# Two-graph GNN kernel: another order of attention and last layer after the GRU, the last residual on VectorE, idle matmuls in four groups of four

### What does this kernel compute?

```python
x = _layernorm(x + _L0_gnn_ref(x, adj, L0_gnn_kernel), axis=-1)          # relu(norm(adj) @ x @ k)
x = _layernorm(x + _L1_gnn_ref(x, adj, nodemask, ...), axis=-1)          # 4 GRU layers, h -> gru(adj.T @ (h @ w), h)
x = _layernorm(x + _L2_gnn_ref(x, adj, W_pre, a_snd, a_rec), axis=-1)    # attention
x = _layernorm(x + _L3_gnn_ref(x, adj, weight, bias), axis=-1)           # degree-normalised

def _L2_gnn_ref(x, adj, W_pre, a_snd, a_rec):
    h = x @ W_pre
    logits = leaky_relu((h @ a_snd)[:, :, None] + (h @ a_rec)[:, None, :], 0.2)
    logits = where(mask, logits, neg_inf)
    att = softmax(logits, axis=1)            # over the senders
    return einsum('bsr,bru->bsu', att, h)

def _L3_gnn_ref(x, adj, weight, bias):
    d_inv = power(sum(adj, -1) + 1e-06, -0.5)
    return (d_inv[:, :, None] * adj * d_inv[:, None, :] @ x) @ weight + bias
```

### Which lines change?

The order of the calls behind the GRU is another one on each engine. VectorE takes X's first two row maxima, then Y's residual and statistics, then X's other two, then Y's four. TensorE runs Y's attention aggregation in one piece and X's last aggregation around it, and the ten idle matmuls that stood ahead of `att_bcast(Y)` become four groups of four, in other places. VectorE copies X's attention aggregate out of PSUM, where ScalarE did so. In the last layer TensorE no longer adds residual and bias: VectorE computes `x3b` = `xs` * degree + scaled bias, and adds it to the result of `l3_lin` on the way into the statistics. The diagonal matrices of ScalarE go.

```diff
         x2 = per_graph("x2", [P, NT, C])
         y = per_graph("y", [P, NT, C])
         xs = per_graph("xs", [P, NT, C])
-        diag3 = per_graph("diag3", [P, NT, P])
+        x3b = per_graph("x3b", [P, NT, C])
         bias3s = per_graph("bias3s", [P, NT, C])
         xo = per_graph("xo", [P, NT, C])
...
         x_agg, x_lin, y_agg, y_lin = (b_agg, b_lin), (b_t, b_u), (b_r, b_xn), (b_z, b_hn)
         agg_banks = {"l0": ((b_agg, b_z), (b_agg, b_u)), "att": (x_agg, y_agg), "l3": (x_agg, y_agg)}
         lin_banks = {"l0": ((b_xn, b_hn), (b_lin, b_agg)), "att": (x_lin, y_lin), "l3": (x_lin, y_lin)}
-        back_banks, es_bank = (x_agg, y_agg), (b_t, b_z)
+        back_banks, es_bank = (x_agg, y_agg), (b_hn, b_z)
         a_in = [[sem(f"a_in_{s}{t}") for t in range(NT)] for s in "xy"]
...
         r_ready, z_ready, n_ready = sem("r_ready"), sem("z_ready"), sem("n_ready")
         pre_n_ready, h_ready = sem("pre_n_ready"), sem("h_ready")
         mask_ready, diag_turned, at_restored = sem("mask_ready"), sem("diag_turned"), sem("at_restored")
-        diag3_ready = event("diag3_ready")
         back_done, bcast_done = event("back_done"), event("bcast_done")
         last_wa_done = event("last_wa_done")
         ecol_ready, umax_ready, nmx_ready = event("ecol_ready"), event("umax_ready"), event("nmx_ready")
...
                 for piece in last:
                     piece()
-            def keep_warm(n, spare_bank):
+            def keep_warm(n, s):
+                pe.wait_ge(var_ready["gru"][s], 2)
                 for _ in range(n):
-                    nc.tensor.matmul(spare_bank[:], wh_hi[:, 0, 0:P], hT_hi[Y][:], start=True, stop=True)
+                    nc.tensor.matmul(agg_banks["att"][s][0][:], wh_hi[:, 0, 0:P], hT_hi[Y][:], start=True, stop=True)
             def turn_diagonal(s):
...
                     last.then_inc(back_done[s], 1)
             def last_times_wa(s):
+                if s == X:
+                    pe.wait_ge(r_ready, STEPS)
                 times_wa(es_bank[s], s).then_inc(last_wa_done[s], 1)
             def att_bcast(s):
...
                 for h in HALVES:
                     pe.wait_ge(x2_ready[s], h + 1)
-                    if h == 0:
-                        pe.wait_ge(umax_ready[s], NT)
+                    if s == Y and h == 0:
+                        pe.wait_ge(umax_ready[X], NT)
+                        pe.wait_ge(umax_ready[Y], NT)
                     residual(lin_banks["att"][s][h], x2[s], h)
             def att_lin(s):
                 for h in HALVES:
                     linear("att", s, h, wpre, False)
-            def l3_agg(s, th):
-                aggregate("l3", s, half(th), xs[s], at[s], lambda t: (xs3_ready[s], t // HT + 1))
-            def l3_lin_start(s, h):
-                pe.wait_ge(xs3_ready[s], h + 1)
-                if h == 0:
-                    pe.wait_ge(bias3s_ready[s], 1)
-                    pe.wait_ge(diag3_ready[s], NT)
-                residual(lin_banks["l3"][s][h], bias3s[s], h)
-                for t in half(h):
-                    nc.tensor.matmul(lin_banks["l3"][s][h][:, cols(t)], diag3[s][:, t, :], xs[s][:, t, :],
-                                     start=False, stop=False)
+            def l3_agg(s, ks):
+                aggregate("l3", s, ks, xs[s], at[s], lambda t: (xs3_ready[s], t // HT + 1))
             def l3_lin(s):
+                pe.wait_ge(xs3_ready[s], 2)
                 for h in HALVES:
-                    linear("l3", s, h, w3, False)
+                    linear("l3", s, h, w3, True)
             turn_adj(X, range(NT))
             turn_adj(Y, range(HT))
...
             for q in range(4, STEPS - 1):
                 step(q, after_h=[lambda: turn(q + 1)])
             step(STEPS - 1, after_h=[lambda: post_back(X)], last=[lambda: last_times_wa(X)])
+            keep_warm(4, X)
             att_bcast(X)
+            keep_warm(4, X)
             post_back(Y)
             last_times_wa(Y)
             att_lin_start(X)
-            keep_warm(10, b_hn)
+            keep_warm(4, X)
+            att_agg(X, half(0))
             att_bcast(Y)
-            att_agg(X, range(NT))
+            keep_warm(4, Y)
+            att_agg(X, half(1))
+            att_lin_start(Y)
             att_lin(X)
-            att_lin_start(Y)
-            att_agg(Y, half(0))
-            l3_agg(X, 0)
-            l3_lin_start(X, 0)
-            att_agg(Y, half(1))
-            l3_agg(X, 1)
-            l3_lin_start(X, 1)
+            att_agg(Y, range(NT))
+            l3_agg(X, (0,))
             att_lin(Y)
+            l3_agg(X, (1,))
+            l3_agg(X, half(1))
             l3_lin(X)
-            l3_agg(Y, 0)
-            l3_lin_start(Y, 0)
-            l3_agg(Y, 1)
-            l3_lin_start(Y, 1)
+            l3_agg(Y, half(0))
+            l3_agg(Y, half(1))
             l3_lin(Y)
...
                 act.wait_ge(shift_ready[s], h + 1)
                 for t in half(h):
-                    last = nc.scalar.activation(xo[s][:, t, :], lin_banks["l3"][s][h][:, cols(t)], ACT.Identity,
+                    last = nc.scalar.activation(xo[s][:, t, :], y[s][:, t, :], ACT.Identity,
                                                 bias=shift[s][:, t:t + 1], scale=rstd[s][:, t:t + 1])
                 last.then_inc(out_ready[s], 1)
-            def degree_diagonal(s, t):
-                if t == 0:
-                    act.wait_ge(deg3_ready[s], 1)
-                nc.scalar.activation(diag3[s][:, t, :], ident[:], ACT.Copy, scale=deg3[s][:, t:t + 1])\
-                    .then_inc(diag3_ready[s], 1)
             def restore_diagonal(s):
                 act.wait_ge(diag_turned, s + 1)
...
             step(2, last=[lambda: split_wh(3), lambda: split_wg(3)])
             step(3, after_r=[lambda: restore_diagonal(X)])
             step(4, after_r=[lambda: restore_diagonal(Y)])
-            step(5, after_u=[lambda: degree_diagonal(X, 0), lambda: degree_diagonal(X, 1)],
-                 last=[lambda: degree_diagonal(X, 2), lambda: degree_diagonal(X, 3)])
-            step(6, after_u=[lambda: degree_diagonal(Y, 0), lambda: degree_diagonal(Y, 1)],
-                 last=[lambda: degree_diagonal(Y, 2), lambda: degree_diagonal(Y, 3)])
-            step(7)
-            for h in HALVES:
-                for t in half(h):
-                    att_logits(X, t)
-                for t in half(h):
-                    att_exp(X, t)
-            att_logits(Y, 0)
-            agg_copy("att", X, 0)
-            att_logits(Y, 1)
-            agg_copy("att", X, 1)
-            att_exp(Y, 0)
-            att_exp(Y, 1)
-            att_logits(Y, 2)
-            att_logits(Y, 3)
-            att_exp(Y, 2)
-            att_exp(Y, 3)
+            for q in range(5, STEPS):
+                step(q)
+            for s in GRAPHS:
+                for h in HALVES:
+                    for t in half(h):
+                        att_logits(s, t)
+                    for t in half(h):
+                        att_exp(s, t)
             agg_copy("att", Y, 0)
             agg_copy("att", Y, 1)
             agg_copy("l3", X, 0)
...
                 dve.wait_ge(agg_done["att"][s], 2)
                 normalise("att", s, h, in_bank("att", s, h), xs).then_inc(xs3_ready[s], 1)
+            def att_agg_copy(s, h):
+                dve.wait_ge(agg_done["att"][s], h + 1)
+                nc.vector.tensor_copy(agg[s][:, h * HN:(h + 1) * HN], agg_banks["att"][s][h][:, 0:HN])\
+                    .then_inc(agg_copied["att"][s], 1)
+            biased_mark = [[0, 0], [0, 0]]
+            def l3_biased(s, h):
+                if h == 0:
+                    dve.wait_ge(bias3s_ready[s], 1)
+                dve.wait_ge(xs3_ready[s], h + 1)
+                for t in half(h):
+                    biased_mark[s][h] = tick(nc.vector.scalar_tensor_tensor(
+                        x3b[s][:, t, :], xs[s][:, t, :], deg3[s][:, t:t + 1], bias3s[s][:, t, :], ALU.mult, ALU.add))
             def l3_moments(s, h):
                 dve.wait_ge(lin_done["l3"][s], h + 1)
-                moments_of(s, h, in_bank("l3", s, h))
+                dve.wait_ge(dve_done, biased_mark[s][h])
                 ts = slice(h * HT, (h + 1) * HT)
+                m = tick(nc.vector.tensor_tensor(y[s][:, ts, :], tiles(lin_banks["l3"][s][h][:])[:, ts, :],
+                                                 x3b[s][:, ts, :], ALU.add))
+                moments_of(s, h, in_y(s), (m, m))
                 nc.vector.scalar_tensor_tensor(ve[s][:, ts], deg3[s][:, ts], LN_EPS, moments[s][:, ts, 1],
                                                ALU.mult, ALU.add).then_inc(var_ready["l3"][s], 1)
...
                                                ALU.mult, ALU.mult).then_inc(shift_ready[s], 1)
             def l3_norm(s, h):
-                normalise("l3", s, h, in_bank("l3", s, h), xo).then_inc(last_out_ready, 1)
+                normalise("l3", s, h, in_y(s), xo).then_inc(last_out_ready, 1)
             loop_sum(X, 0)
```

(34 more changed lines are left out.)

### Where does the old version spend its time?

One profiled execution on the slowest core, in us unless ns is written; L12 is line 12 of the kernel. 1 busy time (PEld: TensorE's weight loads), 2 busy tenths in 40 slices (PEclk: granted clock), 3 DMA queues, 4 the chain that ended last, 5 costly groups with the idle time before them and its releaser, 6 DMA issues.

```text
span 142.4 us, 1799 instructions; the slowest of 8 cores (137.4 to 142.4 us)
## 1 busy us (share of the span) xinstructions
PE 119.2 (84%) x558; PEld 98.4 (69%) x558; DVE 93.1 (65%) x264; ACT 76.3 (54%) x161; POOL 54.9 (39%) x75
## 2 busy tenths in 40 slices
PE   0547979499769999999999999998599996996960
PEld 0446868388557888788788888886487874895850
DVE  0229699718896997994957584878995576008542
ACT  3338688565370674557467778643294277040412
POOL 3134574274961313137153303006909717003321
PEclk9999999999955999999999999999655899999999
DMA  3999970000000000000000000000000000000022
GB/s 106 100 352 218 312 252 12 0 5 2 0 0 0 0 5 0 0 0 0 0 0 2 0 5 0 0 0 0 2 0 0 5 0 0 0 0 0 0 74 74
DMA packets 3752, 5.43 MB, mean 38 GB/s; under 512 B 928, under 2 KB 2080, under 8 KB 3744
## 3 DMA queue, kind: packets, MB, share of 16 engines
q1 hardware_dynamic: 3744, 5.33, 13.5%
HBM read 4.80 MB, written 0.52 MB: 37 GB/s over the span
## 4 chain that ended last, share of the span: by engine, by line
PE 65%; DVE 15%; DMA 6%; SPq 4%; issue 3%; ACT 2%; POOL 2%; POOLq 1%; DVEq 0%
DMA a_raw_y<-in_adj 6%; PE b_u L351 6%; PE b_u L353 6%; PE b_u L352 6%; SPq L208 3%; PE b_hn L423 3%; PE b_r L301 3%; PE b_r L353 3%; PE b_r L352 3%; PE b_r L351 3%; PE b_z L352 2%; PE b_z L351 2%; PE b_agg L301 2%; PE b_z L353 2%; PE b_xn L301 2%
## 5 line engine op out<-in xcount | busy, mean ns | idle before, releaser
L1100 POOL TENSOR_TENSOR rstd_x<-ve_x,exps 128x2 f32<-128x2 f32 x8 | 6.1, 762 | 17.3 <-DVE ve_x L756 11.3
L1100 POOL TENSOR_TENSOR rstd_y<-ve_y,exps 128x2 f32<-128x2 f32 x8 | 5.7, 716 | 15.6 <-DVE ve_y L959 8.6
L628 ACT ACTIVATE uT_hi<-b_u 128x512 fp32r<-128x512 f32 x8 | 4.8, 599 | 11.4 <-PE b_u L353 11.4
L1133 POOL TENSOR_TENSOR hT_lo_y<-hT_y,hT_hi_y 128x512 fp32r<-128x512 f32 x4 | 5.1, 1287 | 13.4 <-ACT hT_hi_y L576 12.7
L853 DVE TENSOR_TENSOR uT_lo<-b_u,uT_hi 128x512 fp32r<-128x512 f32 x8 | 5.5, 691 | 7.0 <-ACT uT_hi L628 7.0
L1133 POOL TENSOR_TENSOR hT_lo_x<-hT_x,hT_hi_x 128x512 fp32r<-128x512 f32 x4 | 5.2, 1290 | 12.5 <-ACT hT_hi_x L576 9.9
L641 ACT ACTIVATE rg<-b_r,half_b 128x512 f32<-128x512 f32 x8 | 5.5, 687 | 7.1 <-PE b_r L353 7.1
L351 PE MATMUL b_u<-a_hi_y,hn_hi_y 128*128 128x512 f32 x16 | 7.4, 463 | 1.1 <-issue 1.1
L864 DVE SCALAR_TENSOR_TENSOR rg<-rg,hb 128x512 f32<-128x512 f32 x8 | 6.6, 822 | 2.5 <-ACT rg L641 2.5
L646 ACT ACTIVATE zg<-b_z,half_b 128x512 f32<-128x512 f32 x8 | 5.5, 688 | 4.7 <-PE b_z L353 4.7
L748 DVE BATCH_NORM_STATS2 stats_y<-b_z 128x6 f32<-128x128 f32 x4 | 1.0, 290 | 10.7 <-PE b_z L316 10.7
(11 more groups left out here) (358 smaller groups left out, 400.4 us busy)
## 6 DMA issues: line engine op xcount, KB each, us to landing
a_raw_x<-in_adj SPq DMA_DIRECT2D x4, 256.0 KB, 5.6
a_raw_y<-in_adj SPq DMA_DIRECT2D x4, 256.0 KB, 7.4
wiht<-in_wiht SPq DMA_DIRECT2D x1, 768.0 KB, 11.4
whht<-in_whht SPq DMA_DIRECT2D x1, 768.0 KB, 10.9
x_x<-in_x SPq DMA_DIRECT2D x1, 256.0 KB, 7.6
x_y<-in_x SPq DMA_DIRECT2D x1, 256.0 KB, 9.7
w1t<-in_w1t SPq DMA_DIRECT2D x1, 256.0 KB, 8.5
out<-xo_x SPq DMA_DIRECT2D x2, 128.0 KB, 1.7
```

Of the source, the lines that this page charges most:

```text
L1100: nc.gpsimd.tensor_tensor(rstd[s][:, ts], ve[s][:, ts], exps[:, NT:NT + HT], ALU.pow)\
L1133: nc.gpsimd.tensor_tensor(hT_lo[s][:], hT[s][:], hT_hi[s][:].bitcast(F32), ALU.subtract)\
```

### What were the times without the change?

| | us |
|---|---|
| time, median of 3 runs (lowest, highest) | 144.01 (143.47 to 145.91) |
| time of the profiled execution | 144.11 |
| its span, slowest core | 142.4 |
| spans of the other cores | 137.4 to 141.8 |
| busy TensorE, VectorE, ScalarE, GpSimd | 119.2, 93.1, 76.3, 54.9 |

### Faster or slower?

The kernel now needs 3.2% less time.

| | before | after |
|---|---|---|
| time, median (lowest, highest), us | 143.74 (142.81 to 145.91) | 138.84 (137.65 to 139.23) |
| ratio, 95% interval | | 0.968 (0.963 to 0.973) |
| profiled span, slowest core, us | 142.4 | 137.0 |
| busy TensorE, VectorE, us | 119.2, 93.1 | 113.3, 96.9 |

The changed kernel is 4.9 us faster. A ratio is taken over the fast executions alone (those near the fastest of their kernel), so it can differ a little from the quotient of two medians. The end of the GRU differs from core to core by 3 to 4 us in both kernels, so the stage behind it is read on each core by itself, between the starts of these instructions: X's last score products (`wa_c,hT_x`, TensorE), Y's last GRU state (`hT_y<-qz,ng`, VectorE), Y's first row maximum (`att_y<-att_y,b_z`, VectorE) and the last pair of output tiles (`xo_y`, VectorE).

The account below looks back on a forecast made before the run. TensorE and what Y's broadcast waits for were taken to set the end: 2 + 2 + 3.5 - 0.7 = 6.8 us off, 137.2 us if the clock holds. With a possible clock fall it predicted 138.5 us, between 135.8 and 141.5.

Parts of the forecast that it names:

- Step one: Behind the GRU, Y's broadcast waits for VectorE instead of ten idle matmuls and comes near 109 us; 2 us off.
- Step two: TensorE's waits of 1.28 us for Y's weighted nodes and 1.27 us for Y's normalised ones shrink; 2 us off.
- Step three: In the last layer, bias and diagonal leave TensorE, four halves all on its path; 3.5 us off.
- The two additions: Two half-width additions on VectorE stand in the last statistics and add 0.7 us.
- The clock may fall: In TensorE's gaps between X's two aggregation parts the granted clock falls, some 3 us back; chance four in ten.

### Why the prediction came out right in its time, and which step was wrong

The forecast was 138.5 us (135.8 to 141.5), and the kernel took 138.84 us. The sum behind it missed twice, in opposite directions, so that the time came out so close is in part luck.

**The main cause.** The 4.01 us gained behind Y's last GRU state come from the new order together with a TensorE clock that the idle matmuls now keep up. With the order and the idle matmuls alone, and the residual left on TensorE, the kernel took 139.56 us and that stage 33.98 us, 3.65 us less than before. The stage, from Y's last state to the last output pair, by order, by where the last residual and bias are added, and by whether the granted clock fell to 0.50 for a part of it:

| us | old order, residual on TensorE | new order, residual on TensorE | new order, residual on VectorE |
|---|---|---|---|
| clock fell | 37.63 | not tried | 36.49 |
| clock held at 1.00 | 36.43 | 33.98 | 33.62 |

Clock fell is the kernel of before and the changed kernel without idle matmuls; clock held in the old order is three cores of the kernel of before with eight idle matmuls added. With the clock held, the order gives 2.45 us and the residual 0.36 us, 2.8 us together; where the clock falls, both together give 1.1 us. The clock gives 1.2 us in the old order and 2.9 us in the new one. The traces show why: before, ten idle matmuls and X's residual took about 6 of the 10.2 us that the slowest core spent at 0.50; in the new order X's real aggregation stands there, so without idle matmuls seven of eight cores ran much of it at half speed. The order has several parts (VectorE's list, GpSimd's list, the copy of X's attention aggregate on VectorE, the place of the idle matmuls), and their shares were not tried one by one.

**Step one, Y's maxima come 2 us earlier because Y's broadcast waits for VectorE and no longer for ten idle matmuls: right with the clock held.** Y's first maximum follows Y's last state after 8.20 us instead of 9.96 us, 1.8 us less in the median (1.3 to 2.2 us by core). The broadcast starts 0.04 us after VectorE's term, and VectorE takes 6.79 us from the last state to that term, where the forecast had 6.8 us. But the order does not do it alone: without idle matmuls seven cores took 9.24 to 9.58 us, and the old order with the clock held took 8.75 us. The forecast also held that the half clock had cost the kernel before little but filler; it had cost 1.2 us, as that filler stood ahead of Y's broadcast. And it did not see another 0.49 us: VectorE used to wait for X's score product before the last gate's addition, and now does that addition first (3.33 us to 2.84 us from the product to Y's state). This is read from the traces and was not tried alone.

**Step two, 2 us of TensorE's waits go: right.** Of the waits of 1.28 us and 1.27 us ahead of Y's attention and Y's last aggregation, 0.79 us are left. With the residual left on TensorE, the stretch from Y's first maximum to the last output pair went from 27.67 us to 25.78 us, 1.89 us less.

**Step three, bias and diagonal off TensorE give 3.5 us, less 0.7 us for the additions, all on TensorE's path: wrong.** It should have given 2.8 us; it gave 25.78 - 25.41 = 0.37 us. The step that failed is that TensorE's saved work is all on the path. Once TensorE had less to do, Y's last aggregate was ready while ScalarE still had X's four output tiles to write, and the copies stand behind them in its list:

```profile
126.47 1.03 PE L300 MATMUL b_r<-at_y,xs_y 128*128 128x256 f32 x4
...
128.00 1.65 ACT L600 ACTIVATE xo_x<-y_x,shift_x,rstd_x 128x128 f32<-128x128 f32 x4 [3.87 <-DVE shift_x L972]
129.56 0.36 ACT L551 ACTIVATE agg_y<-b_r 128x256 f32<-128x256 f32 x1
...
130.06 0.68 PE L315 MATMUL b_z<-w,agg_y 128*128 128x128 f32 x4 [1.70 <-ACT agg_y L551]
```

TensorE has written the first half of Y's aggregate at 127.50 us, and ScalarE stands idle then, but it waits for X's shift and writes X's tiles first. The Trainium skill, page "TensorE: Matmul & The Clock Gate", section "Architectural detail: the array is 16× 32×32, not 1× 128×128", says that ScalarE's queue is strictly first in, first out; this trace agrees, as the copy starts at 129.56 us, when the outputs are done. With the two copies put first the kernel took 136.96 us and the stage 1.94 us less. The residual on VectorE was worth only 0.36 us in the changed kernel and is worth 2.3 us with that swap. In the old order it cost: 144.86 us against 143.81 us, with a wait of 2.81 us at the same place. The forecast followed TensorE and VectorE to the end and took ScalarE, whose order the diff leaves alone there, as free.

**The two additions: 0.7 us forecast, 0.9 us measured.** From the last product's first reader to the last output pair the time went from 2.53 us to 3.45 us, before and then after:

```profile
137.00 0.49 DVE L748 BATCH_NORM_STATS2 stats_y<-b_z 128x6 f32<-128x128 f32 x2 [2.60 <-PE b_z L316]
...
139.53 0.72 DVE L769 TENSOR_SCALAR xo_y<-b_hn,moments_y,rstd_y 128x128 f32<-128x128 f32 x2 [0.66 <-POOL rstd_y L1100]
```

```profile
130.78 0.43 DVE L963 TENSOR_TENSOR y_y<-b_z,x3b_y 128x256 f32<-128x256 f32 x1 [2.74 <-PE b_z L315]
...
134.23 0.60 DVE L742 TENSOR_SCALAR xo_y<-y_y,moments_y,rstd_y 128x128 f32<-128x128 f32 x2 [0.74 <-POOL rstd_y L1099]
```

An addition of 256 columns takes 0.42 to 0.43 us, not half of the 0.69 us of 512 columns. The Trainium skill, page "VectorE: DVE Perf Modes", section "⚠️ The TRN2 errata — SBUF-src ops pay a fixed extra latency per instruction", has (N + 151)/0.96 ns for an fp32 addition of N elements, measured there at 512 and 2048; by that, an estimate, 256 columns take 0.42 us, and the trace agrees.

**The clock may fall, four in ten, for 3 us: it held, and the price was right.** It stayed at 1.00 on all eight cores from 97 to 127 us, though TensorE was busy for only 1.59 us of the 3 us from 109 us on. Without the idle matmuls the stage took 2.9 us more. The forecast read the fall before from a row with 1.66 us busy of 3, but most of that row lies behind the fall, which came at 100.9 us; in the 3 us ahead of it TensorE was busy for 1.38 us. The Trainium skill, page "TensorE: Matmul & The Clock Gate", section "🔬 Part 1: The HAM clock gate (the "warmup" mystery)", says that the throttled clock is the default and that activity releases it; the runs agree, as the same real work ran at 0.50 without the idle matmuls and at 1.00 with them.

With the clock held, the forecast's own sum was 137.2 us, 1.6 us below the measured time. Step three fell short by 2.4 us, and steps one and two by 0.2 and 0.1 us. The 0.49 us that it did not see made up for a part of this, and the 1.3 us that it set aside for a fall that never came covered most of the rest. That is why its time came out right, and it is luck.

### What carries over to other kernels?

When work is taken off the busiest engine, follow every other engine's list at the point where the saved time arrives: an in-order engine that had slack may now hold the copy that everything waits for, and its order has to move with it. What idle matmuls are worth depends on what stands behind the gap: a held clock was worth 1.2 us where filler stood there and 2.9 us where real aggregation did. Where cores differ in an earlier stage, measure between two events on each core; in the changed kernel that turned a spread of 3 us into agreement within 0.03 us.

### What did the runs show of the hardware?

Before the change the granted clock of the slowest core fell at 100.9 us, with TensorE busy for 1.38 us of the 3 us ahead; after it, the clock held through 3 us with 1.59 us busy, behind stretches that were busier (2.98, 2.27 and 2.34 us of 3). How busy TensorE was did not settle it, though. In the old order with eight more idle matmuls, three cores held the clock and five did not, in the same program and the same order of work: core 3 held behind 3 us with 1.54 us busy, and core 0 fell to 0.50 at the same point of the work, behind 3 us with 1.54 us busy.
